# One transformer block per core: the input in four loads, and new orders, engines and PSUM banks for every step

**Trace summary.** How to read it: one execution, slowest core, us unless ns; L and a number is a source line. 1 busy time by engine, 2 the same in 40 slices (tenths; PEclk the granted TensorE clock), 3 DMA queues, 4 the chain that set the end, 5 groups by cost and what they waited for, 6 DMA issues and landing times.

```text
span 72.6 us, 1412 instructions; the slowest of 8 cores (72.0 to 72.6 us)
## 1 busy us (share of the span) xinstructions
PE 63.4 (87%) x393; PEld 40.1 (55%) x393; DVE 58.4 (80%) x227; ACT 52.7 (73%) x132; POOL 38.0 (52%) x81
## 2 busy tenths in 40 slices
PE   0989976799988999999779989999999999899970
PEld 0969754355664886462442276233372565788960
DVE  0157999899999999999998998576318999999920
ACT  2514679769966678999959996999998647366620
POOL 5607899864874869660954701791002127647300
PEclk9999999999999999999999999999999999999999
DMA  0795000000000000000000000000000000010021
GB/s 0 208 194 158 10 0 0 0 0 9 0 14 0 0 0 0 0 0 0 0 0 0 0 5 9 0 0 0 0 0 0 0 9 0 0 36 0 0 72 36
DMA packets 2503, 1.38 MB, mean 19 GB/s; under 512 B 320, under 2 KB 2496, under 8 KB 2496
## 3 DMA queue, kind: packets, MB, share of 16 engines
q1 hardware_dynamic: 2352, 1.23, 7.1%
q10 hardware_dynamic: 144, 0.07, 0.3%
HBM read 1.03 MB, written 0.26 MB: 18 GB/s over the span
## 4 chain that ended last, share of the span: by engine, by line
DVE 38%; PE 28%; issue 10%; ACT 9%; POOL 6%; DMA 5%; DVEq 0%; POOLq 0%; ACTq 0%
ACT probs L524 5%; DMA x<-x_in 5%; DVE h L635 4%; DVE psum L565 4%; PE psum L809 4%; PE psum L909 3%; DVE ht L591 3%; PE psum L967 3%; DVE ht L586 3%; PE psum L929 2%; POOL hq L338 2%; PE psum L955 2%; ACT L414 2%; DVE hq L597 2%; PE psum L839 2%
## 5 line engine op out<-in xcount | busy, mean ns | idle before, releaser
L524 ACT ACTIVATE probs<-psum 128x1024 f32<-128x1024 f32 x20 | 19.0, 1032 | 1.1 <-PE psum L955 1.0
L967 PE MATMUL psum<-probs,v_sb 128*32 128x512 f32 x80 | 10.2, 602 | 0.1
L809 PE MATMUL psum<-ident 128*128 128x128 f32 x38 | 8.3, 359 | 1.9 <-POOL ident L318 1.9
L345 POOL TENSOR_TENSOR rstd<-vareps,half 128x1 f32<-128x1 f32 x8 | 4.4, 550 | 10.5 <-ACT square L475 10.5
L392 POOL TENSOR_SCALAR_AFFINE_SELECT probs<-probs 128x1024 f32<-128x1024 f32 x6 | 6.8, 1144 | 4.0 <-ACT probs L524 4.0
L809 PEld LDWEIGHTS psum<-ident 128*128 128x128 f32 x38 | 7.3, 268 | 2.0 <-POOL ident L318 1.9
L863 PE MATMUL psum<-wT,xT 128*128 128x352 f32 (+2 forms) x20 | 6.5, 423 | 0.5 <-ACT xT L427 0.4
L955 PE MATMUL psum<-qT,kT 32*128 32x512 f32 x40 | 5.9, 490 | 0.5 <-DVE kT L602 0.2
L872 PE MATMUL psum<-wT,xT 128*128 128x352 f32 (+2 forms) x20 | 6.3, 412 | 0.1
L955 PEld LDWEIGHTS psum<-qT,kT 32*128 32x128 f32 x40 | 2.8, 181 | 5.9 <-ACT probs L524 2.5
L338 POOL TENSOR_TENSOR hq<-ht,hscale 128x352 f32<-128x352 f32 (+1 forms) x5 | 3.6, 711 | 4.0 <-DVE ht L591 4.0
(11 more groups left out here) (134 smaller groups left out, 161.7 us busy)
## 6 DMA issues: line engine op xcount, KB each, us to landing
out<-x_out SPq DMA_DIRECT2D x4, 64.0 KB, 1.6
wraw<-in_L_ffn_w_gate SPq DMA_DIRECT2D x1, 192.0 KB, 3.5
wraw<-in_L_ffn_w_up SPq DMA_DIRECT2D x1, 192.0 KB, 3.3
x<-x_in SPq DMA_DIRECT2D x1, 192.0 KB, 4.1
wraw<-in_L_ffn_w_down SPq DMA_DIRECT2D x1, 176.0 KB, 5.0
wqkv_sb<-in_L_attn_w_qkv SPq DMA_DIRECT2D x1, 96.0 KB, 4.8
x<-x_in ACTq DMA_DIRECT2D x1, 64.0 KB, 3.3
wo_sb<-in_L_attn_w_o SPq DMA_DIRECT2D x1, 64.0 KB, 4.2
```

The costliest lines, as they stand in the source:

```text
L524: act.activation(probs[:, at:at + PAIR * J * P], psum[:, first:first + PAIR * 512], ACT.Exp, scale=ATT_SCALE).then_inc(s_exp.of(n), 1)
L809: pe.matmul(bank(place, P), ident[:, :], ident[:, :], start=True, stop=True)
L967: ins = pe.matmul(bank(PV_BANK[t])[g * ROWS:(g + 1) * ROWS, :], cols(v_sb, kt * G + g, ROWS), group_probs(m, g), start=m == FIRST_STEP[t], ...
```

**Starting point.**

| | us |
|---|---|
| median of 3 runs | 74.69 (74.16 to 75.22) |
| profiled execution | 74.32 |
| its span, slowest core | 72.6 (cores 72.0 to 72.6) |
| TensorE matmul busy | 63.4 (87%) |
| VectorE busy | 58.4 (80%) |
| ScalarE busy | 52.7 (73%) |
| GpSimd busy | 38.0 (52%) |

**Computes.**

```python
x = x + 0.5 * ffn(layernorm(x))            # x: 512 x 128 per core
x = x + attention(layernorm(x))
x = x + 0.5 * ffn(layernorm(x))

def ffn(x):                                 # weights 352 x 128, 352 x 128, 128 x 352
    h = silu(fp4_linear(x, w_gate)) * fp4_linear(x, w_up)
    return fp4_linear(h, w_down)            # fp4_linear quantises and dequantises
                                            # both operands in blocks of 16

def attention(x):                           # 16 query heads, 4 key heads of 8
    q, k, v = split(x @ w_qkv)
    q, k = rope(l2norm(q)), rope(l2norm(k))
    p = softmax(causal(q @ k.T / sqrt(8)))
    return (p @ v) @ w_o
```

**Change tried.** Tiles 1 to 3 of the input become three loads with a semaphore each, in the same place of SyncE's queue; the transposes of the tiles wait each for its own. GpSimd learns low_q and low_k, and VectorE learns evac_x1. The engine of a number of steps, all bank tables, and the lists of all four compute engines are new; the mathematics of each step is the same. (SQUARED_LATE, a new tuple, is empty, so the two conditions that name it choose as before.) The diff, cut to its core; the lists not shown are reordered in the same manner.

```diff
-        s_xdeq = Signal("x_quantised", "GGGGVGGG")
+        s_xdeq = Signal("x_quantised", "G" * 8)
-        s_hdeq = Signal("h_quantised", "GVVVGGGGVV")
+        s_hdeq = Signal("h_quantised", "GVGVGGGGGV")
-        s_xTe = Signal("xq_evacuated", "AAAAVAAA")
+        s_xTe = Signal("xq_evacuated", "AAAAVVAV")
-        s_hTe = Signal("h_evacuated", "AAAAAAAVAA")
+        s_hTe = Signal("h_evacuated", "AAAAAAAAAV")
-        s_x1T = Signal("x1_ready", "AAAA")
-        s_xout = Signal("out_ready", "VAAV")
+        s_x1T = Signal("x1_ready", "AVAA")
+        s_xout = Signal("out_ready", "AAAV")
-        s_v = Signal("v_ready", "VAAV")
+        s_v = Signal("v_ready", "AAVV")
-        s_rot = Signal("rotated", "GGVV")
+        s_rot = Signal("rotated", "VVGG")
-        s_qhi = Signal("q_high", "AVVV")
-        s_klo = Signal("k_low", "VVVV")
-        s_qlo = Signal("q_low", "VVVV")
+        s_qhi = Signal("q_high", "AAVV")
+        s_klo = Signal("k_low", "VVVG")
+        s_qlo = Signal("q_low", "VVVG")
-        s_kTe = Signal("kT_evacuated", "AVVV")
+        s_kTe = Signal("kT_evacuated", "AAVA")
-        s_oTe = Signal("oT_evacuated", "VAVA")
+        s_oTe = Signal("oT_evacuated", "VVVA")
...
-            sp.dma_start(xd[:, 1:NT, :], xv[:, 1:NT, :]).then_inc(l_xrest, 16)
+            for t in range(1, NT):
+                sp.dma_start(cols(x, t, D), x_in[t * P:(t + 1) * P, :]).then_inc(l_x[t], 16)
...
+            def low_q(t):
+                pool.wait_ge(*s_qhi.done(t))
+                pool.tensor_tensor(q_parts(t)[:, :, 2:4, :], twice(span(qn, t, H * HD)),
+                                  q_parts(t)[:, :, 0:2, :].bitcast(F32), ALU.subtract).then_inc(s_qlo.of(t), 1)
...
-            divide_blocks(qh, 3); root_a(0); rope_cos(0); rope_sin(0); rotate(0); root_a(1); rope_sin(1)
-            rope_cos(1); rotate(1); root_a(2); rope_cos(2); rope_sin(2); root_a(3); rope_sin(3); hide_later(2)
-            hide_later(3); rope_cos(3); hide_later(4); hide_later(5); root_x(4); hide_later(6); root_x(5)
-            hide_later(7); back_x(4); dequantise(qx, 5); root_x(6); back_x(6); dequantise(qx, 6); dequantise(qh, 4)
+            divide_blocks(qh, 3); rope_cos(0); rope_sin(0); dequantise(qh, 2); root_a(0); rope_cos(1); rope_sin(1)
+            root_a(1); rope_cos(2); root_a(2); rope_sin(2); root_a(3); rotate(2); rope_cos(3); hide_later(2)
+            hide_later(3); rope_sin(3); rotate(3); low_q(3); low_k(3); hide_later(4); hide_later(5); root_x(4)
+            back_x(4); dequantise(qx, 4); hide_later(6); hide_later(7); root_x(5); dequantise(qx, 5); root_x(6)
...
             def transpose_x0(t, *emptied):
-                if t < 2:
-                    pe.wait_ge((l_x0, l_xrest)[t], 16)
+                pe.wait_ge(l_x[t], 16)
...
-            pe.wait_ge(ident_made, 1); keep_clock(4, 6); transpose_x0(0); keep_clock(1, 0); centre_x0(0)
-            keep_clock(5, 2); transpose_x0(1, s_sqv.done(0), s_xdiv.done(0)); transpose_x0(2); transpose_x0(3)
-            centre_x0(1); centre_x0(2); centre_x0(3, s_xcode.done(0)); transpose_x(0); keep_clock(2, 5)
+            pe.wait_ge(ident_made, 1); keep_clock(4, 2); transpose_x0(0); keep_clock(1, 3); centre_x0(0)
+            keep_clock(4, 2); transpose_x0(1); transpose_x0(2); transpose_x0(3)
+            keep_clock(1, 4, s_sqv.done(0), s_xdiv.done(0)); centre_x0(1); centre_x0(2); keep_clock(1, 2)
+            centre_x0(3, s_wcode.done(0)); transpose_x(0); transpose_w(0, s_wcode.done(1))
```

More of the change, by code:

```diff
@@ L49, in macaron_block @@
     FIRST = [first for first, count in TOGETHER.items() for _ in range(count)]
+    SQUARED_LATE = ()
     HALVED = ()
     RING = 8
[L55 to L74, removed]
+    W_BANK = (5, 2, 6)
+    WBIG_BANK = (0, 5, 4)
+    CW_BANK = (5,)
+    X0_BANK = (2, 7, 2, 3)
+    XC_BANK = (4, 4, 7, 0, 5, 0, 1, 3)
+    XBIG_BANK = (1, 6, 1, 3, 1, 4, 2, 0)
+    X_BANK = (2, 1, 5, 2, 4, 6, 6, 6)
+    G_BANK = (5, 6, 5, 5, 6, 3, 5, 2, 4, 1)
+    U_BANK = (7, 1, 6, 2, 5, 4, 2, 1, 6, 2)
+    HBIG_BANK = (7, 1, 7, 0, 7, 4, 3, 7, 4, 5)
+    H_BANK = (4, 4, 2, 3, 6, 5, 0, 2, 5, 4)
+    D_BANK = (3, 1, 2, 3, 7, 3, 1, 7)
+    P_BANK = (5, 0, 6, 7)
+    NORM_BANK = (6, 1, 0, 6)
+    K_BANK = (2, 6, 1, 4)
+    Q_BANK = (3, 1, 0, 6)
+    SCORE_BANK = (4, 2, 4, 6, 4, 2, 4, 0, 2, 4, 0, 2, 6, 2, 6, 0, 2, 6, 0, 2)
+    PV_BANK = (1, 7, 5, 4)
+    PVT_BANK = (7, 7, 5, 5)
+    O_BANK = (6, 7, 7, 2)
     with ExitStack() as ctx:
@@ L143, in macaron_block @@
                               for at in range(4))
-        l_x0, l_xrest, l_rope, l_wqkv, l_wo, l_gate, l_up, l_down, stored = (sem(n) for n in (
-            "x0_loaded", "xrest_loaded", "rope_loaded", "wqkv_loaded", "wo_loaded", "wgate_loaded", "wup_loaded",
+        l_rope, l_wqkv, l_wo, l_gate, l_up, l_down, stored = (sem(n) for n in (
+            "rope_loaded", "wqkv_loaded", "wo_loaded", "wgate_loaded", "wup_loaded",
             "wdown_loaded", "stored"))
+        l_x = [sem(f"x{t}_loaded") for t in range(NT)]
         w_padded, zeroed, ident_made, half_made, eps_made, hide_made, ident16_made, h_padded, v_ones, c_made = (sem(n) for n in (
@@ L384, in rotate, with low_k @@
                                    ALU.add).then_inc(s_rot.of(t), 1)
+            def low_q(t):
+                pool.wait_ge(*s_qhi.done(t))
+                pool.tensor_tensor(q_parts(t)[:, :, 2:4, :], twice(span(qn, t, H * HD)),
+                                  q_parts(t)[:, :, 0:2, :].bitcast(F32), ALU.subtract).then_inc(s_qlo.of(t), 1)
+            def low_k(t):
+                pool.wait_ge(*s_khi.done(t))
+                pool.tensor_tensor(k_parts(t)[:, :, :, 1, :], twice(span(kn, t, G * HD)),
+                                  k_parts(t)[:, :, :, 0, :].bitcast(F32), ALU.subtract).then_inc(s_klo.of(t), 1)
             def hide_later(n):
@@ L393, in hide_later @@
                                    pattern=[[0, PAIR * J], [1, P]], channel_multiplier=-1).then_inc(s_sel.of(n), 1)
[L395 to L398, removed]
-            divide_blocks(qh, 3); root_a(0); rope_cos(0); rope_sin(0); rotate(0); root_a(1); rope_sin(1)
-            rope_cos(1); rotate(1); root_a(2); rope_cos(2); rope_sin(2); root_a(3); rope_sin(3); hide_later(2)
-            hide_later(3); rope_cos(3); hide_later(4); hide_later(5); root_x(4); hide_later(6); root_x(5)
-            hide_later(7); back_x(4); dequantise(qx, 5); root_x(6); back_x(6); dequantise(qx, 6); dequantise(qh, 4)
-            divide_blocks(qh, 5); root_x(7); back_x(7); dequantise(qx, 7); dequantise(qh, 5); dequantise(qh, 6)
-            divide_blocks(qh, 7); divide_blocks(qh, 9); dequantise(qh, 7)
+            identity(); attention_constants(); divide_blocks(qw, 0); divide_blocks(qw, 1); root_x(0); back_x(0)
+            dequantise(qx, 0); dequantise(qw, 0); dequantise(qw, 1); root_x(1); root_x(2); back_x(1); back_x(2)
+            dequantise(qx, 1); dequantise(qx, 2); divide_blocks(qw, 2); root_x(3); divide_blocks(qh, 0); back_x(3)
+            dequantise(qx, 3); dequantise(qw, 2); dequantise(qh, 0); divide_blocks(qh, 1); divide_blocks(qh, 2)
+            divide_blocks(qh, 3); rope_cos(0); rope_sin(0); dequantise(qh, 2); root_a(0); rope_cos(1); rope_sin(1)
+            root_a(1); rope_cos(2); root_a(2); rope_sin(2); root_a(3); rotate(2); rope_cos(3); hide_later(2)
+            hide_later(3); rope_sin(3); rotate(3); low_q(3); low_k(3); hide_later(4); hide_later(5); root_x(4)
+            back_x(4); dequantise(qx, 4); hide_later(6); hide_later(7); root_x(5); dequantise(qx, 5); root_x(6)
+            back_x(6); dequantise(qx, 6); dequantise(qh, 4); root_x(7); divide_blocks(qh, 5); back_x(7)
+            dequantise(qx, 7); dequantise(qh, 5); dequantise(qh, 6); divide_blocks(qh, 7); divide_blocks(qh, 9)
+            dequantise(qh, 7); dequantise(qh, 8)
         @block.scalar
@@ L408, in load_weights @@
             def load_weights():
-                act.dma_start(x[:, 0:D], x_in[0:P, :]).then_inc(l_x0, 16)
+                act.dma_start(x[:, 0:D], x_in[0:P, :]).then_inc(l_x[0], 16)
             def load_table(n, function):
@@ L469, in square_x @@
             def square_x(u):
-                act.wait_ge(*s_xmax.done(u))
+                act.wait_ge(*(s_xdiv if u in SQUARED_LATE else s_xmax).done(u))
                 if u == 0:
@@ L531, in _ @@
[L531 to L535, removed]
@@ L536, in _ @@
-            exp(11); evac_o(1); square_x(4); exp(12); square_x(5); exp(13); magnify(qx, 4); magnify(qx, 5); exp(14)
-            exp(15); exp(16); exp(17); exp(18); exp(19); load_table(2, ACT.Silu); silu(4); square_x(6); evac_x(5)
+            load_weights(); evac_x0(0); load_table(0, ACT.Silu); square_x(0); magnify(qw, 0); magnify(qx, 0)
+            evac_x0(1); evac_x0(2); magnify(qw, 1); evac_x0(3); square_x(1); evac_x(0); square_x(2); evac_w(0)
+            magnify(qx, 1); magnify(qx, 2); evac_w(1); silu(0); square_x(3); evac_x(1); evac_x(2); magnify(qx, 3)
@@ new lines, in _ @@
```

(112 more changed lines are left out.)

30 lines of the change are left out of this document (removed).

**Forecast.** One dependency chain over five engines, its limit changing by stage: VectorE until the scores, ScalarE's exponentials also nearly full from 31 to 44 us. 74.69 - 0.2 (loads) - 0.3 (dequantisation, moved steps) - 0.5 (collisions) = 73.7 us, range 72.6 to 75.0 us.

**After the run.** The edit saved 1.3% of the run time.

The changed kernel takes 73.64 us (median of 4, 73.51 to 73.74), the kernel before 74.45 us in the same set of runs (74.16 to 75.22). The ratio is 0.9871, with a 95% interval of 0.9824 to 0.9919: a gain of 1.3%, or 0.8 us.

What follows compares the result with a forecast made beforehand.

Steps and rivals of the forecast that it cites:

- The loads: At the start, transposes of tiles 1 to 3 may start as each tile lands, before tile 0's work ends: 0.2 us.
- The hidden tile's dequantisation, the last tile's low parts and the exchanged evacuations: Third hidden tile's dequantisation (0.52 us on VectorE) and last tile's low parts go to GpSimd, evacuations are exchanged: 0.3 us.
- The collisions: VectorE steps stretched under GpSimd work; rotation sums move to GpSimd, freeing some 1.4 us of VectorE, counted at 0.5 us.
- the second collision: VectorE's rotation sum into rot, usually 0.31 us, took 0.92 us at 39.44 us; within the collisions' 0.5 us.
- The exponentials of ScalarE as the limit between 31 and 44 us: ScalarE, busy 11.85 of 13.00 us with exponentials, lets no more than 1.15 us of idle time be taken out there.
- the way to the other side: TensorE waits for slower GpSimd's new steps, VectorE meets other long steps: two 0.7 us waits, 76.1 us; over 2% slower 0.06.

**Why the prediction was right, and which of its steps were not.**

The prediction of 73.7 us (72.6 to 75.0 us) held: 73.64 us was measured. That it came so close was luck. It took 1.0 us off a start of 74.69 us, the median of three runs, where a fourth made it 74.45 us and the gain 0.8 us; and of its three terms one brought nothing that could be seen, one came by another way than it said, and one acted on the slowest core alone.

**Main cause.** Two gains and one loss make the 0.8 us. The first gain is that one pair of GpSimd mask steps no longer runs against VectorE. In the kernel before it started at 38.5 us and stretched VectorE's rotation sum from 0.32 to 0.91 us; in the changed kernel it starts at 41.5 us and stretches no VectorE step. A single added wait in the kernel before, which holds this pair back and changes nothing else, took the fastest core from 72.03 to 71.40 us, 0.63 us. The loss is 0.35 us: the changed kernel's fastest core is only at 71.75 us, so its other new orders, banks and engines cost that much there. The second gain is that the eight cores end together: the slowest was 0.73 us behind the fastest and is 0.15 us behind. With the input in one load again and all else as changed it was 0.68 us behind, and the kernel took 74.17 us. In sum the slowest core's span went from 72.76 to 71.90 us, 0.86 us, of which the fastest core, the first gain less the loss, gives 0.3 us, and the spread 0.6 us, most of it by the three small loads. (The median time of the same executions fell by a little less, from 74.33 to 73.64 us.)

**The loads, counted at 0.2 us.** The prediction said that the transposes could start as each tile lands, while VectorE had other work then. Both are so (6.1 to 6.8 us instead of 7.2 us, with the block maximum of tile 1 even later, 8.62 us against 8.39 us), but the term was of the wrong kind. It was read from one core's rows, and the split does nothing for an undisturbed core: with the split alone the kernel before stayed at 72.01 us on its fastest core. What it does is keep the slowest core closer. In the changed lists that core was 0.68 us behind with one load and 0.15 us with three (0.24 to 0.27 us in three variants of those lists with more executions), so 0.4 to 0.5 us. The mechanism seen was a late second weight: on the slowest core of the profiled execution with one load its block maximum started at 6.19 us instead of 5.57 us. In the lists of before the split alone brought the spread from 0.73 to 0.38 us, but 11 of the 30 executions of before had a core 0.9 to 1.4 us behind, and without these its spread is 0.49 us. What makes such a core was not found, so what the split is worth in those lists stays open. The rows that were quoted were themselves of such a late core, whose tile 0 came at 4.09 us and whose span was 72.6 us.

**The hidden tile's dequantisation, the last tile's low parts and the exchanged evacuations, counted at 0.3 us.** Of the dequantisation nothing is left when the scores begin: the first exponential starts at 30.69 us instead of 30.80 us on undisturbed cores, while the first hidden tile, before that move, was already 0.2 us ahead (12.70 against 12.89 us). This step failed; it wasn't tried alone. The low parts are another matter. With them back on VectorE and the mask steps held off, the changed kernel's fastest core ended at 72.20 us instead of 71.75 us, so in the changed order they are worth 0.45 us. In the order before they were worth next to nothing (71.35 us with all three steps of the last tile on GpSimd, 71.40 us with them on VectorE and the masks held).

**The collisions, counted at 0.5 us.** The right place with the wrong reason. The prediction named two collisions and took them to end because the rotation sum would leave VectorE. The first, the low part of k of tile 2, was as long after as before, 1.11 us. The second went because the mask pair moved, not because the sum did: with the sum on GpSimd but the low parts on VectorE, the masks ran at 38.5 us again and stretched a cast from 0.29 to 1.22 us, and the kernel took 74.7 us. The prediction had some 1.4 us of VectorE come free; it was 0.95 us (12.37 to 11.42 us busy between 31 and 44 us). What the second collision was worth at the end was 0.63 us.

**The exponentials of ScalarE as the limit between 31 and 44 us, so that only part of VectorE's time would arrive.** This failed. The busy time of ScalarE (11.85 of 13 us) hid that its queue waits for VectorE right behind the twelfth exponential. With all three steps of tile 3 back on VectorE, the first block maximum of the second stage came 1.17 us later (43.83 against 42.66 us), ScalarE waited 0.79 us for it, and the fastest core ended 1.15 us later. In these runs nearly all of a delay of VectorE before that point reached the end.

**What was left out.** That a new order can cost as well as bring (0.35 us on every core) stood only in the way to the other side, as waits of TensorE for GpSimd's new steps. Those didn't come: the transposes of the last tile's q and k began at 41.37 and 42.25 us, 0.7 us after GpSimd had written each. The loss shows in ScalarE's list instead. The changed kernel, core 7, at the thirteenth exponential and at the table load right behind the last one:

```profile
44.73 1.93 ACT L538 ACTIVATE probs<-psum 128x1024 f32<-128x1024 f32 x2
...
52.59 1.28 ACT L428 ACT_TABLE_LOAD   x1
```

The same two in the kernel before with the three steps of the last tile on GpSimd, core 1, undisturbed:

```profile
43.65 1.02 ACT L534 ACTIVATE probs<-psum 128x1024 f32<-128x1024 f32 x1
...
52.21 1.28 ACT L424 ACT_TABLE_LOAD   x1
```

The seventh exponential starts at 37.4 us in both. The thirteenth starts 1.1 us later in the changed kernel, behind the second square instead of ahead of it, and the last one ends 0.4 us later, as much as the whole loss. Which of the new orders makes it wasn't tried alone.

The Trainium skill, page "SBUF — State Buffer", section "Who interferes with whom", says that a VectorE instruction with two SBUF inputs contends with a GpSimd instruction that reads SBUF, that casts can contend too, and that the later one is blocked for the whole instruction. By that rule, the traces agree: the rotation sum, with two SBUF inputs, began at 38.86 us and was done at 39.8 us, just after the first mask of 1.1 us from 38.5 us; and the cast that began at 39.57 us was done at 40.79 us, just after the second mask ended at 40.65 us.

**What to carry to other kernels.**

Where two engines can block each other, look for what the long steps of one run against, and try first to shift them by a wait: here one wait gave the fastest core 0.63 us, where the whole change gave 0.3 us. (The time was 73.6 us in the two executions at full clock, and 75.0 and 75.3 us in the two with cores at a clock of 0.977; the wait and the three loads together weren't tried.) Moving a step to another engine also moves everything behind it in that engine's list, and this side effect may be the gain. In a program on many cores, compare the spans of all cores before reading the slowest one's rows: a late load on one core looks like a slow program, and here smaller loads brought 0.4 to 0.5 us that no undisturbed core showed.

**What the runs showed of the hardware that was not expected.**

With the lists of the kernel before (also with one of the three edits to it), single cores now and then had a mean granted clock of 0.977 and ended at 72.8 to 73.6 us: 26 cores in 51 executions of the kernel before, and 9 in 18 of its three variants. With the changed lists, in the changed kernel and five variants, no single core did in 48 executions; in two of these the four cores of one die were at 0.84 to 0.92. But as many cores of the kernel before, 26, ended just as late (72.8 to 73.6 us) with a recorded clock of 0.997 to 1.000, so that the clock isn't shown to be the cause of the lateness. Such late cores, with either clock, came up in 32 of its 51 executions. No trace was taken of one, so what TensorE did before its clock fell, and why no core of the changed lists had it, stays open.

The landing time of one load varied from core to core within one execution: in the kernel before the 192 KB load of tiles 1 to 3 landed 4.1 to 5.4 us after its issue, the 64 KB load of tile 0 after 2.7 to 3.3 us. In the changed kernel tile 0 landed after 2.2 to 2.8 us. That isn't the work of the split: with the changed lists and one load it was 2.0 to 2.7 us, with the lists of before and three loads 2.6 to 3.2 us, and in one execution of the kernel before with the masks held 2.1 to 3.3 us.
